# One decoder layer on one core: the write stage in another order, and the last attention units with four heads at once

## The chip, the cores and the metric

The kernel runs on one core of a Trainium2 chip. The metric is the time of one execution in device microseconds (us); the time of a kernel is the median of several executions. The core's engines run their own instruction lists side by side and wait for each other through semaphores: TensorE (PE in the rows; PEld is its weight load), VectorE (DVE), ScalarE (ACT), GpSimd (POOL) and SyncE (SP, which here only issues transfers). TensorE writes its results to PSUM, a small memory of eight banks; the other data lie in SBUF.

## What is computed

Three blocks, each followed by a layer normalisation of `x + block(x)`, on 2 sequences of 512 positions (1024 rows of 1024 features, float32): a causal self-attention with 32 heads, a block here called read, attention and write, and a feed-forward block with integer weights. The change lies in the end of the first block and in the write of the second. Cut to that:

```python
def rat_write(res, y, wod_w, wab_w, wab_b, du_w, du_b):
    o_d = y @ wod_w.T                    # 256 outputs and 8 "delta" columns
    A_B = y @ wab_w.T + wab_b            # 48 A, 48 B, 16 skip columns
    delta = softplus(o_d[..., H:] @ du_w.T + du_b)
    A_neg = -softplus(A_logit)
    A_bar = exp(delta * A_neg)
    B_bar = (A_bar - 1.0) / (A_neg - SSM_EPS) * B_proj
    return hs * [A_bar, 1] + out * [B_bar, delta * B_skip]

qkv_in = rat_read(hidden, ...)
hidden = rat_write(hidden, attention(qkv_in), attn weights)     # first write
g_in, u_in = rat_read(hidden, ...)                              # read
mlp_out = silu(g_in @ w0.T) * (u_in @ w1.T)                     # gate and up
hidden = rat_write(hidden, mlp_out, mlp weights)                # second write
x = layernorm(x + hidden)
```

## The kernel before

The program is a row of stages with a barrier between them. **Self-attention** handles the heads in eight groups of four (`over_groups`); a group has eight units of 128 query rows. For a unit TensorE makes the scores (`score_products`, L189, into `sa_S`), VectorE adds the mask and finds the extremes (L250), ScalarE takes exponentials (L240), GpSimd multiplies by the inverse sums (L357), TensorE turns the result (`turn_pair`, L206) and multiplies it with the values (`value_products`, L219). Turning lags one unit, the value products two. While a group runs, the projections of the next one stand between these steps ("beside"). In the last group there is nothing left to project from its fourth unit on; from there (`alone_from`) the scores are made for two heads at a time, the second two behind the value products.

**The write stage** (`cross_write`) handles the rows in four pairs of 128-row tiles, PAIRS = 4, numbered 0 to 3. Each pair has two writes, (0, p) with the attention's output and (1, p) with the gated output, so there are eight jobs; the table JOBS sets their order, and job k is its k-th entry. One job is:
- `products(k)` on TensorE: the columns of out, A, B, skip and delta in two PSUM banks W, eight matmuls for a first write, sixteen for a second one, and a bias product (L1424) that ends each tile. They wait until VectorE has used the W of the job before (`o_used`), those of a second write also until both halves of its gated input stand (`gated`).
- `front(k)`: ScalarE copies the delta columns, TensorE turns and multiplies them, ScalarE makes the parts of the two softplus.
- on VectorE `logs`, `coefficients`, `out_gain` (L1650, which frees W), `softplus`, `exponents`; then `exps(k)` on ScalarE; then `less_kept`, `less_one`, `weigh` (L1684) and `add_kept`, which adds the product to the residual (L1690 for a first write, L1694 for a second one).

Between a pair's two writes lie `read(p)` on TensorE (L1452, L1457), its statistics on VectorE and GpSimd, `norm(p)` on ScalarE, and the gate: eight steps `gate_up` on TensorE, each of four matmuls (eight records in the trace, L1477) into one of two PSUM banks GU0 and GU1 in turn; ScalarE lifts each bank with a copy and a SiLU (`silus`), and VectorE multiplies four steps at a time (`gates(p, 0)` and `gates(p, 1)`). After a second write come `final_stats(p)` on VectorE, a reciprocal root on GpSimd and `final(p)` on ScalarE, and SyncE stores the pair. GpSimd's queue adds the new residual to x with a transfer within SBUF that accumulates (`residual(p)`, L1839).

Each engine's order is written out by hand as a list of such calls: nothing is moved by a scheduler. The three functions of ScalarE's tables (logarithm, exponential, SiLU) are loaded by `front`, `exps` and `silus`, once per call.

Of the kernel before, what the change touches and what calls it, by code (L numbers as in the profile page):

```python
# [7 lines left out]
F32 = mybir.dt.float32  # L8
# [7 lines left out]
P = 128  # L16
# [587 lines left out]
def self_attention(nc, mem, sem, C, X, scratch, rope, kept):  # L604
# [4 lines left out]
    with ExitStack() as ctx:  # L609
# [51 lines left out]
        with nc.Block() as block:  # L661
# [83 lines left out]
            def _(pe):  # L745
# [122 lines left out]
            def _(dve):  # L868
# [26 lines left out]
                def group(g, r):  # L895
                    def aside(step, wanted):
# [4 lines left out]
                                 alone_from=UNITS if has_next(g, 1) else (len(PLAN) - LEAD) // 2, beside=aside)  # L901
# [430 lines left out]
def cross_write(nc, mem, sem, C, scratch, x2, inputs):  # L1332
# [5 lines left out]
    JOBS = ((0, 0), (0, 1), (0, 2), (1, 0), (0, 3), (1, 1), (1, 2), (1, 3))  # L1338
# [5 lines left out]
    with ExitStack() as ctx:  # L1344
# [14 lines left out]
        gain = sb("gain", [P, 2, HID, CH], F32)  # L1359
# [13 lines left out]

        residual_added = [sem(f"residual_added{p}") for p in range(PAIRS)]
        names = ("ones_made", "w_done", "low_t_ready", "a_ready", "low_turned", "low_ready", "delta_done", "logs_ready",
                 "o_used", "d_used", "prod_ready", "em_ready", "h_ready", "h_turned", "h_lifted", "read_done",
# [17 lines left out]

        def job_of(w, p):

            return JOBS.index((w, p))

        with nc.Block() as block:
# [10 lines left out]
            def _(pe):  # L1410
                def products(k):
# [3 lines left out]
                    else:  # L1415
                        pe.wait_ge(E["gated"], 2 * (p + 1))
                        y = mt[p % 2][:, :, :]
                    for j in range(2):
                        if k:
                            pe.wait_ge(E["o_used"], 2 * (k - 1) + j + 1)  # L1420
                        for c in range(YC[w]):
                            pe.matmul(W[:, j, 0:WIDE], y[:, c, j * P:(j + 1) * P], wod[w][:, c, :], start=(c == 0),
                                      stop=False)
                        pe.matmul(W[:, j, HID:HID + AB], ones[:, :], wab_b[w][:, :], start=False,  # L1424
                                  stop=True).then_inc(E["w_done"], 1)
# [42 lines left out]
                def gate_up(p, lo, hi):  # L1468
                    for m in range(lo, hi):
                        n = MC * p + m  # L1470
                        if n >= 2:
                            pe.wait_ge(E["gu_lifted"], n - 1)
                        for gu in range(2):
                            for kc in range(2):
                                if m == 0:
                                    pe.wait_ge(E["yn_lifted"], 4 * p + 2 * gu + kc + 1)
                                last = pe.matmul(GU[n % 2][:, gu, :], ctx_w[:, kc, gu, m * P:(m + 1) * P],  # L1477
# [3 lines left out]
                def front(k, p=None):  # L1481
                    products(k)
# [14 lines left out]
                front(4)  # L1497
                gate_up(1, 4, MC)
                read(2)
                front(5, 2)  # L1500
# [3 lines left out]
                front(6, 3)  # L1504
                gate_up(3, 0, MC)
                front(7)

            @block.scalar
            def _(act):
# [53 lines left out]
                def silus(p, lo, hi):  # L1563
# [5 lines left out]
                    for m in range(lo, hi):  # L1569
                        n = MC * p + m  # L1570
                        act.wait_ge(E["gu_done"], n + 1)
                        act.copy(mt[p % 2][:, m, :], GU[n % 2][:, 1, :])
                        act.activation(silu[:, m, :], GU[n % 2][:, 0, :], ACT.Silu).then_inc(E["gu_lifted"], 1)
# [15 lines left out]
                exps(2)  # L1589
                silus(0, 4, MC)  # L1590
                lift_h(1)
                norm(1)
                front(3, 1)
                silus(1, 0, 4)
                exps(3)
                front(4)
                silus(1, 4, MC)
                lift_h(2)
                final(0)
                norm(2)  # L1600
                exps(4)
# [5 lines left out]
                norm(3)  # L1607
                front(6, 3)
# [4 lines left out]
                front(7)  # L1613
                final(2)
                exps(7)
# [4 lines left out]
            def _(dve):  # L1620
                chain = Chain(dve, dve_order, len(JOBS) * (len(SERIES) + 15) + PAIRS * 3)
# [26 lines left out]
                def out_gain(k):  # L1648
                    for j in range(2):
                        dve.tensor_tensor(  # L1650
                            gain[:, j, :, :].rearrange("p (s r) c -> p s r c", r=RH),
# [18 lines left out]
                def less_kept(k):  # L1670
                    w, p = JOBS[k]
                    dve.wait_ge(E["o_used"], 2 * (k + 1))
                    res = x1[p] if w == 0 else h[p]
                    chain(dve.tensor_tensor(flat(gain)[:, :, 0:3], flat(gain)[:, :, 0:3], features(res)[:, :, 0:3],
# [8 lines left out]
                def weigh(k):  # L1683
                    chain(dve.tensor_tensor(rows_of(gain), rows_of(gain), rows_of(less), ALU.mult))  # L1684

                def add_kept(k):
                    w, p = JOBS[k]
                    x = x1[p][:, :, :].rearrange("p j d -> p (j d)")
# [3 lines left out]
                    else:  # L1692
                        dve.wait_ge(residual_added[p], 16)
# [20 lines left out]
                def final_stats(p):  # L1714
                    for j in range(2):
# [35 lines left out]
                gates(0, 1)  # L1751
                weigh(2)
                add_kept(2)
                read_stats(1)
# [3 lines left out]
                softplus(3)  # L1758
                exponents(3)
                gates(1, 0)  # L1760
# [3 lines left out]
                gates(1, 1)  # L1764
                add_kept(3)
                final_stats(0)
                logs(4)
                read_stats(2)
# [3 lines left out]
                exponents(4)  # L1772
                less_kept(4)
                less_one(4)
                weigh(4)
                add_kept(4)
# [3 lines left out]
                softplus(5)  # L1780
                exponents(5)
                gates(2, 0)
                less_kept(5)
                less_one(5)
                gates(2, 1)
                weigh(5)
                read_stats(3)
                add_kept(5)
                final_stats(1)
# [3 lines left out]
                softplus(6)  # L1793
                exponents(6)
                gates(3, 0)
                less_kept(6)
                less_one(6)
                gates(3, 1)
                weigh(6)
                add_kept(6)  # L1800
                final_stats(2)
# [4 lines left out]
                exponents(7)  # L1806
# [576 lines left out]
```

## Time and profile before

| | us |
|---|---|
| median of 3 runs (1650.09 to 1657.70) | 1655.64 |
| the profiled execution's own time | 1659.02 |
| its span, first to last instruction | 1656.3 |
| TensorE busy in it | 1460.7 (88%) |
| VectorE busy | 1026.2 (62%) |
| ScalarE busy | 669.9 (40%) |
| GpSimd busy | 361.2 (22%) |

A page of the profile gives busy shares over the whole span; what a change in one stage is worth is read from that stage alone. The granted clock is that of TensorE, as a share of its full speed: 1.00 is 2.4 GHz, 0.50 is 1.2 GHz, and a value between them is a mean over a stretch with both.

### The profile page before, as it was taken

The numbers are of one execution on the slowest core, as the hardware profiler recorded it, in microseconds if no ns is written. First come the engines' busy times: TensorE is split into PE (matmuls) and PEld (weight loads), VectorE is DVE, ScalarE is ACT, GpSimd is POOL, SyncE is SP. The second block draws the span as 40 slices with busy tenths as digits, with TensorE's granted clock in tenths as the row PEclk, the third lists the DMA queues.
The fourth block names the chain that finished last, engine by engine and source line by source line (L and its number), as shares of the span: only waits on it lengthen the run. The fifth ranks groups of instructions, "written<-read, shape, count | busy, mean of one in ns | idle before, by whom it ended". The sixth has DMA issues, their size and how long they took to land. (4 is left out here: it accounts for less than half of the span.)

```text
span 1656.3 us, 26012 instructions
## 1 busy us (share of the span) xinstructions
PE 1460.7 (88%) x8930; PEld 1112.7 (67%) x8930; DVE 1026.2 (62%) x2271; ACT 669.9 (40%) x1608; POOL 361.2 (22%) x494
## 2 busy tenths in 40 slices
PE   6999999999986999488877978729999999999984
PEld 4777777777755877355545656517787777777773
DVE  4465555555565455378867576466666676666657
ACT  4554555555442222266646546333212222222212
POOL 2454554555342222033310011000000000000004
PEclk9999999999967999689988989759999999999997
DMA  4110120110044543070002110042122221212207
GB/s 178 39 52 14 65 67 22 44 65 27 2 140 134 159 120 96 29 292 2 2 3 50 26 51 6 21 152 77 55 74 76 76 75 53 75 55 72 63 3 202
DMA packets 54156, 116.48 MB, mean 70 GB/s; under 512 B 7174, under 2 KB 29720, under 8 KB 53272
## 3 DMA queue, kind: packets, MB, share of 16 engines
q1 hardware_dynamic: 52312, 106.60, 19.2%
q0 software_dynamic: 1728, 8.39, 2.6%
q8 instruction: 67, 1.10, 0.3%
q14 instruction: 49, 0.40, 0.1%
HBM read 86.66 MB, written 24.12 MB: 67 GB/s over the span
## 5 line engine op out<-in xcount | busy, mean ns | idle before, releaser
L1979 PE MATMUL ffn_GU<-x2h,ffn_hi 128*128 128x512 f32 x704 | 278.7, 396 | 3.7 <-issue 3.7
L1979 PE MATMUL ffn_GU<-x2l,ffn_hi 128*128 128x512 f32 x704 | 276.2, 392 | 0.0
L357 POOL TENSOR_TENSOR sa_probs<-sa_probs,sa_inverse 128x128 f32<-128x128 f32 (+3 forms) x256 | 176.8, 720 | 216.5 <-DVE sa_inverse L309 215.7
L757 PE MATMUL sa_projected<-xh,wh 128*128 128x512 f32 x384 | 161.3, 420 | 17.0 <-DVE xl L871 12.1
L2088 ACT ACTIVATE ffn_gate<-ffn_GU,ffn_scales 128x512 f32<-128x512 f32 x44 | 30.4, 690 | 347.7 <-PE ffn_GU L1979 347.7
L240 ACT ACTIVATE sa_probs<-sa_S,sa_shift 128x128 f32<-128x128 f32 (+3 forms) x256 | 132.0, 525 | 67.0 <-DVE sa_shift L250 66.5
L1979 PEld LDWEIGHTS ffn_GU<-x2h,ffn_hi 128*128 128x128 f32 x704 | 133.2, 189 | 32.2 <-issue 3.9
L1995 PE MATMUL Y<-ffn_hi,ffn_hh 128*128 128x512 f32 x352 | 143.4, 407 | 12.2 <-DVE ffn_raw L2209 4.6
L757 PE MATMUL sa_projected<-xh,wl 128*128 128x512 f32 x384 | 153.9, 401 | 0.0
L757 PE MATMUL sa_projected<-xl,wh 128*128 128x512 f32 x384 | 153.6, 400 | 0.0
L1979 PEld LDWEIGHTS ffn_GU<-x2l,ffn_hi 128*128 128x128 f32 x704 | 133.2, 189 | 27.6
L231 DVE COPY sa_probs_t<-sa_T 128x128 f32<-128x128 f32 (+2 forms) x192 | 88.2, 486 | 96.4 <-PE sa_T L206 95.7
L250 DVE CUSTOM_DVE_ANT_0 sa_S<-sa_S,causal 128x128 f32<-128x128 f32 (+3 forms) x256 | 118.8, 520 | 36.7 <-PE sa_S L189 33.5
L1995 PE MATMUL Y<-ffn_hi,ffn_hl 128*128 128x512 f32 x352 | 140.6, 399 | 0.0
L1943 POOL DMA_DIRECT2D x_then_sums<-scratch_x x8 | 6.9, 866 | 519.0 <-DVE x_then_sums L2199 519.0
L2173 DVE TENSOR_TENSOR x_then_sums<-x_then_sums,Y 128x1024 f32<-128x1024 f32 x72 | 87.1, 1220 | 37.5 <-PE Y L1995 37.5
L757 PEld LDWEIGHTS sa_projected<-xh,wh 128*128 128x128 f32 x384 | 72.9, 190 | 47.8 <-issue 27.2
L206 PE MATMUL sa_T<-ident,sa_probs 128*128 128x128 f32 x640 | 98.0, 285 | 7.3 <-DVE sa_probs_t L231 6.1
L206 PEld LDWEIGHTS sa_T<-ident,sa_probs 128*128 128x128 f32 x640 | 80.2, 146 | 26.6 <-issue 10.3
L2158 DVE SCALAR_TENSOR_TENSOR ffn_h<-ffn_GU,ffn_scales,ffn_gate 128x512 f32<-128x512 f32 x44 | 33.0, 751 | 94.1 <-ACT ffn_gate L2088 94.1
L1995 PEld LDWEIGHTS Y<-ffn_hi,ffn_hh 128*128 128x128 f32 x352 | 66.9, 190 | 34.4 <-DVE x_then_sums L2173 7.1
L757 PEld LDWEIGHTS sa_projected<-xl,wh 128*128 128x128 f32 x384 | 73.2, 191 | 19.7 <-issue 3.8
(268 smaller groups left out, 2892.1 us busy)
## 6 DMA issues: line engine op xcount, KB each, us to landing
ffn_raw<-in_ffn SPq DMA_DIRECT2D x66, 512.0 KB, 3.7
raw_weights<-in_wqkv SPq DMA_DIRECT2D x24, 512.5 KB, 4.4
raw_weights<-in_wo SPq DMA_DIRECT2D x8, 512.0 KB, 5.8
scratch_x<-raw_weights SPq DMA_DIRECT2D x8, 512.0 KB, 3.3
x_pair<-scratch_x SPq DMA_DIRECT2D x4, 1024.0 KB
x_pair<-x_then_sums POOLq DMA_DIRECT2D x4, 1024.0 KB, 7.1
scratch_x<-x_then_sums SPq DMA_DIRECT2D x4, 1024.0 KB, 4.0
x_then_sums<-scratch_x POOLq DMA_DIRECT2D x8, 512.0 KB, 6.9
```

What stands on the lines that cost most here:

```text
L206: last = pe.transpose(A.T[:, j % 2, kc, :], A.probs[:, u % RING, j, kc * P:(kc + 1) * P], C.ident[:, :])
L231: eng_copy(A.probs_t[:, u % RING, j, 0:n, :], A.T[:, j % 2, 0:n, :]).then_inc(A.lifted_s if lifted_by_scalar(j) else A.lifted_v, 1)
L240: act.activation(A.probs[:, s % RING, j, 0:n], A.S[:, j, 0:n], ACT.Exp, bias=A.shift[:, s % RING, j:j + 1], scale=-1.0, accum_out=A.sums[: ...
L250: dve.tensor_tensor_reduce(A.S[:, j, 0:n], A.S[:, j, 0:n], C.causal[:, SEQ - n:SEQ], -scale, FAR, ALU.add, ALU.min, accum_out=A.shift[:, s ...
L357: last = pool.tensor_tensor(p, p, A.inverse[:, u % RING, j:j + 1].broadcast_to((P, n)), ALU.mult)
L757: last = pe.matmul(bank[:, :], w[:, m, c, :], x[:, c, at], start=(k == 0), stop=(k == len(terms) - 1), skip_group_check=True)
L1943: pool.dma_start(acc[:, t, :], scratch["x2"][t], accum_op=ALU.add).then_inc(x2_added[t], 16)
L1979: last = pe.matmul(bank, w[s][m][:, c * P:(c + 1) * P], x[:, c, at], start=(n == 0), stop=(n == len(terms) - 1))
L1995: last = pe.matmul(Y[t % 2][:, at], h[:, s, t * P:(t + 1) * P], w[s][2][:, at], start=(n == 0), stop=(n == len(terms) - 1))
L2088: act.activation(gate[:, pos % 2, :], G[th], ACT.Silu, scale=scales[:, s, 0:1]).then_inc(gate_ready, 1)
L2158: dve.scalar_tensor_tensor(hf[:, pos % 2, :], U[th], scales[:, s, 1:2], gate[:, pos % 2, :], ALU.mult, ALU.mult).then_inc(h_ready, 1)
L2173: dve.tensor_tensor(acc[:, t, :], acc[:, t, :], Y[t % 2][:, :], ALU.add).then_inc(added, 1)
```

## The change

Five edits, the first in the self-attention, the others in the write stage.

1. `alone_from` is UNITS always: the last group's units make the scores of all four heads at once, as all others do.
2. JOBS puts the first write of pair 3 ahead of the second write of pair 0, and the lists of TensorE, ScalarE, VectorE and GpSimd follow: job 3 is now (0, 3), job 4 is (1, 0). `read(2)` and `read(3)` move between the two halves of the gate of pairs 1 and 2.
3. The products of a second write are made in two parts: the first four chunks need only the first half of the gated input, the other four the second.
4. In the last pair the gate steps 2, 3, 6 and 7 use the two PSUM banks T instead of GU, so that four banks go round, and `silus(3)` is one call of eight steps with `exps(6)` and `final(1)` behind it.
5. For pairs 0 to 2 the sum `x + gain` of a second write is no longer made by VectorE but by an accumulating transfer on GpSimd's queue (`add_gain`). `gain` becomes two buffers; VectorE waits for the transfer in `final_stats(p)` and before a buffer is used again. `final_stats(p)` moves behind `softplus` of the next job, that of pair 2 behind `exponents(7)`.

```diff
                     fused_tensor(pe, A, sets[r], sets[1 - r], C, g,
-                                 alone_from=UNITS if has_next(g, 1) else (len(PLAN) - LEAD) // 2,
+                                 alone_from=UNITS,
...
-    JOBS = ((0, 0), (0, 1), (0, 2), (1, 0), (0, 3), (1, 1), (1, 2), (1, 3))
+    JOBS = ((0, 0), (0, 1), (0, 2), (0, 3), (1, 0), (1, 1), (1, 2), (1, 3))
...
-        gain = sb("gain", [P, 2, HID, CH], F32)
+        gains = [sb(f"gain{r}", [P, 2, HID, CH], F32) for r in range(2)]
...
+        def gate_bank(p, m):
+
+            if p == PAIRS - 1 and m % 4 >= 2:
+                return T[:, m % 2, :].rearrange("p (g t) -> p g t", g=2)
+            return GU[m % 2][:, :, :]
+
+        def lifted_first(p, m):
+
+            if p == PAIRS - 1 and m >= 2:
+                return MC * p + max(m - 3, 0)
+            return MC * p + m - 1
...
-                def products(k):
+                def products(k, part, parts):
...
-                        pe.wait_ge(E["gated"], 2 * (p + 1))
+                        pe.wait_ge(E["gated"], 2 * p + part + 1)
...
-                        for c in range(YC[w]):
+                        for c in range(part * YC[w] // parts, (part + 1) * YC[w] // parts):
...
-                            pe.wait_ge(E["gu_lifted"], n - 1)
+                            pe.wait_ge(E["gu_lifted"], lifted_first(p, m))
...
-                gate_up(0, 0, MC)
+                gate_up(0, 0, 4)
+                front(3)
+                gate_up(0, 4, MC)
                 read(1)
-                front(3, 1)
+                products(4, 0, 2)
+                front(4, 1, 2)
                 gate_up(1, 0, 4)
...
+                silus(3, 0, MC)
+                exps(6)
                 final(1)
-                silus(3, 0, 4)
-                exps(6)
-                silus(3, 4, MC)
                 front(7)
...
                 def out_gain(k):
+                    if k >= 2 and JOBS[k - 2][0] == 1:
+                        dve.wait_ge(gain_added[JOBS[k - 2][1]], 16)
...
                 def weigh(k):
+                    w, p = JOBS[k]
+                    if w == 1:
+                        dve.wait_ge(residual_added[p], 16)
...
+                    if w == 1:
+                        dve.sem_inc(E["weighed"], 1)
...
                 def final_stats(p):
+                    if p < PAIRS - 1:
+                        dve.wait_ge(gain_added[p], 16)
...
+                def add_gain(p):
+                    pool.wait_ge(E["weighed"], p + 1)
+                    pool.dma_start(x1[p][:, :, :].rearrange("p j d -> p (j d)"), rows_of(gains[job_of(1, p) % 2]),
+                                   accum_op=ALU.add).then_inc(gain_added[p], 16)
```

How the order moves, at three places. First TensorE in the write stage, from the gate of pair 0 to the products of job 3 or 4 (GU is the gate, `x_then_sums` on L1452 is the read, `W<-wod,y_all` a first write's products, `W<-wod,mt` a second one's). Before:

```order
L1477 MATMUL GU<-ynt,ctx_w 128x256 x32
L1452 MATMUL T<-ident,x_then_sums 128x128 x16
L1457 MATMUL read_out<-read_w,ht 128x64 x8
L1457 MATMUL T<-read_w,ht 128x64 x8
L1422 MATMUL W<-wod,mt 128x376 x8
L1424 MATMUL W<-wab_b,ones 128x112
```

After:

```order
L1493 MATMUL GU<-ynt,ctx_w 128x256 x16
L1436 MATMUL W<-wod,y_all 128x376 x4
L1439 MATMUL W<-wab_b,ones 128x112
L1436 MATMUL W<-wod,y_all 128x376 x4
L1439 MATMUL W<-wab_b,ones 128x112
L1447 MATMUL DL<-ident,low_t 8x128 x2
L1454 MATMUL DL<-du,low 128x256 x2
L1493 MATMUL GU<-ynt,ctx_w 128x256 x16
L1467 MATMUL T<-ident,x_then_sums 128x128 x16
L1472 MATMUL read_out<-read_w,ht 128x64 x8
L1472 MATMUL T<-read_w,ht 128x64 x8
L1436 MATMUL W<-wod,mt 128x376 x12
```

The whole of a first write's TensorE work now stands between the two halves of the first gate, and of the second write's matmuls twelve run before the first bias product: all eight of part one and four of part two.

Next VectorE, from the second half of the gate of pair 2 to the next job's logarithms (`mt<-mt,silu` is `gates`, `gain<-gain,one_less_exp` is `weigh`, `stats_w` is `final_stats`, `stats_r` the read's statistics). Before:

```order
L1711 TENSOR_TENSOR mt<-mt,silu 128x1024
L1684 TENSOR_TENSOR gain<-gain,one_less_exp 128x2048
L1701 BN_STATS stats_r<-read_out 128x6 x2
L1705 BN_AGGR mv_r<-stats_r 128x2 x2
L1701 BN_STATS stats_r<-T 128x6 x2
L1705 BN_AGGR mv_r<-stats_r 128x2 x2
L1694 TENSOR_TENSOR x_pair<-x_pair,gain 128x2048
L1717 BN_STATS stats_w<-x_pair 128x6 x4
L1721 BN_AGGR mv_w<-stats_w 128x2 x2
L1626 TENSOR_SCALAR log_ratio<-a_log 128x96
```

After:

```order
L1731 BN_STATS stats_r<-T 128x6 x2
L1735 BN_AGGR mv_r<-stats_r 128x2 x2
L1741 TENSOR_TENSOR mt<-mt,silu 128x1024
L1712 TENSOR_TENSOR gain<-gain,one_less_exp 128x2048
L1647 TENSOR_SCALAR log_ratio<-a_log 128x96
```

The addition to `x_pair` is gone from VectorE, the read's statistics stand ahead of the gate's second half, and `stats_w` follows later, behind the next `softplus`.

Last TensorE in the last group of the self-attention, from its fourth unit on (`sa_S` are scores, `sa_T` turned parts, `sa_O` value products). Before:

```order
L189 MATMUL sa_S<-kh,qh 128x512 x2
L189 MATMUL sa_S<-kh,ql 128x512 x2
L189 MATMUL sa_S<-kl,qh 128x512 x2
L206 MATMUL sa_T<-ident,sa_probs 128x128 x6
L219 MATMUL sa_O<-sa_probs_t,v 32x128 x8
L189 MATMUL sa_S<-kh,qh 128x512 x2
L189 MATMUL sa_S<-kh,ql 128x512 x2
L189 MATMUL sa_S<-kl,qh 128x512 x2
L206 MATMUL sa_T<-ident,sa_probs 128x128 x6
```

After:

```order
L189 MATMUL sa_S<-kh,qh 128x512 x4
L189 MATMUL sa_S<-kh,ql 128x512 x4
L189 MATMUL sa_S<-kl,qh 128x512 x4
L206 MATMUL sa_T<-ident,sa_probs 128x128 x6
L219 MATMUL sa_O<-sa_probs_t,v 32x128 x8
L206 MATMUL sa_T<-ident,sa_probs 128x128 x6
```

Each of the five units has one set of scores with four heads in place of two sets with two.

## Rows read from the trace of the kernel before

**Rows 1.** Busy time in a stretch: the write stage (window, length, busy, clock, DMA).

```profile
839.00:1103.00 264.00, 190.61 (x753) 132.87 (x754) 172.01 (x264) 131.78 (x241) 21.37 (x57) 0.83 0.12 32
```

**Rows 2.** Who waited for whom, write stage: us in total, times, longest.

```profile
ACT low_t L1515 <- PE W L1424: 37.3, 7, 13.2
DVE mt L1711 <- ACT silu L1573: 37.2, 7, 9.6
DVE log_ratio L1626 <- ACT coef L1520: 31.4, 5, 10.3
...
PE W L1422 <- DVE gain L1650: 18.6, 3, 9.8
```

**Rows 3.** TensorE in order of time: start, duration, what, idle before and releaser.

```profile
888.90 0.47 PE L1424 MATMUL W<-wab_b,ones 1*128 1x112 f32 x2
...
896.73 7.17 PE L1477 MATMUL GU<-ynt,ctx_w 128*128 128x256 f32 x32 [0.89 <-ACT silu L1573]
...
940.90 2.69 PE L1422 MATMUL W<-wod,y_all 128*128 128x376 f32 x8
...
946.64 0.47 PE L1424 MATMUL W<-wab_b,ones 1*128 1x112 f32 x2
...
962.31 1.95 PE L1457 MATMUL T<-read_w,ht 128*128 128x64 f32 x16
974.06 8.31 PE L1422 MATMUL W<-wod,mt 128*128 128x376 f32 x16 [9.80 <-DVE gain L1650]
...
987.96 0.47 PE L1424 MATMUL W<-wab_b,ones 1*128 1x112 f32 x2
...
1014.69 5.32 PE L1422 MATMUL W<-wod,mt 128*128 128x376 f32 x16 [2.08 <-DVE mt L1711]
...
1025.59 0.47 PE L1424 MATMUL W<-wab_b,ones 1*128 1x112 f32 x2
...
1028.81 3.72 PE L1477 MATMUL GU<-ynt,ctx_w 128*128 128x256 f32 x16
1035.83 10.01 PE L1477 MATMUL GU<-ynt,ctx_w 128*128 128x256 f32 x32 [3.29 <-ACT silu L1573]
1049.46 6.57 PE L1477 MATMUL GU<-ynt,ctx_w 128*128 128x256 f32 x16 [3.62 <-ACT silu L1573]
...
1070.70 0.47 PE L1424 MATMUL W<-wab_b,ones 1*128 1x112 f32 x2
```

**Rows 4.** ScalarE in order of time, two places of the write stage.

```profile
905.52 1.28 ACT L1564 ACT_TABLE_LOAD   x1
...
947.44 0.17 ACT L1515 COPY low_t<-W 128x16 f32<-128x16 f32 x1
```

**Rows 5.** VectorE in order of time, the last two groups of the write stage.

```profile
1090.86 2.47 DVE L1717 BATCH_NORM_STATS2 stats_w<-x_pair 128x6 f32<-128x512 f32 x4
1093.47 0.28 DVE L1721 BATCH_NORM_AGGREGATE mv_w<-stats_w 128x2 f32<-128x12 f32 x2
```

**Rows 6.** Groups by line, write stage: a second write's additions (busy, mean ns).

```profile
L1694 DVE TENSOR_TENSOR x_pair<-x_pair,gain 128x2048 f32<-128x2048 f32 x4 | 9.1, 2281 | 0.1
```

**Rows 7.** The tile of the pairs' sums: its accumulating transfers, issue to landing.

```profile
DMA to landing us min/median/max: 7.0/7.1/7.2
```

**Rows 8.** Busy time in three stretches, columns as in rows 1.

```profile
988.40:1026.10 37.70, 33.93 (x164) 25.38 (x164) 24.95 (x41) 22.07 (x45) 5.45 (x12) 1.00 0.12 25
1030.00:1057.00 27.00, 19.11 (x60) 14.88 (x58) 12.04 (x16) 15.84 (x28) 0.00 (x0) 0.75 0.10 39
472.00:500.00 28.00, 24.64 (x181) 16.81 (x183) 15.26 (x54) 10.35 (x38) 12.24 (x18) 0.50 0.19 58
```

**Rows 9.** TensorE in order of time: scores of four heads, and of two.

```profile
435.17 0.50 PE L189 MATMUL sa_S<-kh,qh 32*128 32x512 f32 x4
...
463.50 0.50 PE L189 MATMUL sa_S<-kh,qh 32*128 32x512 f32 x2
```

**Rows 10.** The line of the scores alone, last five units (busy PE, PEld, clock).

```profile
463.40:495.00 31.60, 11.33 (x60) 6.80 (x60) 0.63 0.33 117
```

More of the change, by code:

```diff
@@ L1476, in gate_up, with front @@
                                     pe.wait_ge(E["yn_lifted"], 4 * p + 2 * gu + kc + 1)
-                                last = pe.matmul(GU[n % 2][:, gu, :], ctx_w[:, kc, gu, m * P:(m + 1) * P],
+                                last = pe.matmul(to[:, gu, :], ctx_w[:, kc, gu, m * P:(m + 1) * P],
                                                  ynt[:, 2 * gu + kc, :], start=(kc == 0), stop=(kc == 1))
                         last.then_inc(E["gu_done"], 1)
-                def front(k, p=None):
-                    products(k)
+                def front(k, p=None, parts=1):
+                    products(k, parts - 1, parts)
                     if p is not None:
@@ L1492, in _ @@
                 front(2, 0)
[L1493 removed]
+                gate_up(0, 0, 4)
+                front(3)
+                gate_up(0, 4, MC)
                 read(1)
[L1495 removed]
+                products(4, 0, 2)
+                front(4, 1, 2)
                 gate_up(1, 0, 4)
[L1497 removed]
+                read(2)
                 gate_up(1, 4, MC)
[L1499 to L1500 removed]
+                products(5, 0, 2)
+                front(5, 2, 2)
                 gate_up(2, 0, 4)
@@ L1503, in _ @@
                 gate_up(2, 4, MC)
-                front(6, 3)
+                products(6, 0, 2)
+                front(6, 3, 2)
                 gate_up(3, 0, MC)
-                front(7)
+                products(7, 0, 2)
+                front(7, parts=2)
             @block.scalar
@@ L1592, in _ @@
                 norm(1)
-                front(3, 1)
+                exps(3)
+                front(4, 1)
                 silus(1, 0, 4)
-                exps(3)
-                front(4)
+                lift_h(2)
+                exps(4)
                 silus(1, 4, MC)
-                lift_h(2)
-                final(0)
                 norm(2)
-                exps(4)
                 front(5, 2)
@@ L1607, in _ @@
                 norm(3)
+                final(0)
                 front(6, 3)
+                silus(3, 0, MC)
+                exps(6)
                 final(1)
-                silus(3, 0, 4)
-                exps(6)
-                silus(3, 4, MC)
                 front(7)
+                exps(7)
                 final(2)
-                exps(7)
                 final(3)
@@ L1673, in less_kept @@
                     res = x1[p] if w == 0 else h[p]
+                    gain = gains[k % 2]
                     chain(dve.tensor_tensor(flat(gain)[:, :, 0:3], flat(gain)[:, :, 0:3], features(res)[:, :, 0:3],
@@ L1780, in _ @@
                 softplus(5)
+                final_stats(0)
                 exponents(5)
@@ L1793, in _ @@
                 softplus(6)
+                final_stats(1)
                 exponents(6)
@@ L1806, in _ @@
                 exponents(7)
+                final_stats(2)
                 less_kept(7)
@@ L1843, in _ @@
                 residual(1)
+                residual(2)
                 read_rstd(1)
-                residual(2)
+                residual(3)
+                read_rstd(2)
+                add_gain(0)
+                read_rstd(3)
                 final_rstd(0)
-                read_rstd(2)
-                residual(3)
-                read_rstd(3)
+                add_gain(1)
                 final_rstd(1)
+                add_gain(2)
                 final_rstd(2)
```

48 lines of the change are left out of this document (24 added, 24 removed).

## The prediction, made before the changed kernel ran

> **What bounds the kernel now.** I read busy time by stage first, then the waits of the write stage, then TensorE's instructions there in order of time. The write stage is the loosest part of the kernel: 264 us, of which TensorE is busy 190.6 and VectorE 172.0, at a mean granted clock of 0.83 [rows 1]. Neither engine is the bound; they wait for each other [rows 2]. VectorE waits 37.2 us for ScalarE's SiLU before the gate products and 31.4 us for the first parts of a job's logarithms; ScalarE waits 37.3 us for W, and TensorE 18.6 us for VectorE to free W. So the reader should follow when each job's products are done ("W ends", the bias product of its second tile): every chain of a job starts there. In the trace of before W ends at 889.4 (third first write), 988.4, 1026.1 and 1071.2 (the last job) [rows 3] (start of an L1424 row plus its 0.47), and the last statistics end at 1093.75 [rows 5].
>
> **The new order of the write stage, from W end to W end.** Up to the first half of the first gate nothing moves; four steps took 7.17 us, so the half that begins at 896.73 ends at about 900.3 [rows 3].
> - *Job 3, now the last first write.* W is free by then, and its products take 6.2 us (940.90 to 947.1 for the same form): W ends at 906.5. ScalarE has its table loaded at 905.52 + 1.28 = 906.8 [rows 4]. From the copy that follows such a load (947.44) to the end of the next read (962.31 + 1.95 = 964.3) the kernel before does what the new one does here, turn, delta products, four gate steps, read: 16.8 us. So 923.6.
> - *Job 4, second write of pair 0.* Its products take 11.4 us when nothing holds them (1014.69 to 1026.1). W ends at 935.0. Adding up VectorE's list, it is some 3.5 us late for this job's logarithms, but TensorE wants `out_gain` of job 4 only at the next products, 24 us later: that costs nothing.
> - *Jobs 5 and 6.* Before, 988.4 to 1026.1 is one round of just the new shape: turn, four gate steps, read, four gate steps, products. It took 37.6 us, 2.1 of them TensorE's wait for the gate's second half at 1014.69. In two parts the first sixteen records, 5.3 us, cover that wait, so a round is 35.5, two are 71.0, and W ends at 1006.0. That makes TensorE the bound of these rounds (33.9 of 37.7 busy at clock 1.00 [rows 8]); VectorE has 25.0 of work in one and loses 2.3 of it.
> - *Job 7.* Before, this took 45.1 us: the gate waits 3.29 us for ScalarE, then 3.62 us behind `exps(6)`, and runs slowly (10.01 us for four steps against 7.17). With four banks TensorE can run four steps ahead while ScalarE is still at its logarithms, and `exps(6)` and `final(1)` stand behind. So 2.75 us from W end to the first step (1026.06 to 1028.81), eight steps of 1.79 us, 14.3, and products of 11.4 without the 2 us wait: 28.4. W ends at 1034.4.
> - *The tail.* From there to the last statistics were 22.6 us (1071.2 to 1093.75); `final_stats(2)` now stands inside it and adds 2.9 (1090.86 to 1093.75) [rows 5]. End at 1059.9.
>
> The stage gains 1093.75 - 1059.9 = 33.9 us. Steps of T's banks are counted like those of GU. What follows the stage waits for the last pair's store in either version.
>
> **The sums added by a transfer.** Three additions of 2.28 us leave VectorE [rows 6]. I count them at nothing, since TensorE sets the rounds; without that cover they would be worth up to 6.8. The transfer of a gain is not in the trace; its nearest row is the accumulating transfer of the residual, same size, same queue, SBUF to SBUF: 7.0 to 7.2 us [rows 7]. Its wait stands in `final_stats(p)`, with `exponents` of the next job queued behind it on VectorE and ScalarE's `exps` waiting for those. From `weigh` to that wait VectorE's list takes about 16.7 us for pairs 0 and 1 (8 of them waiting for W) and 14.2 for pair 2, so 7.2 is covered by about 9 and 7. Bounds: nothing, and 7 us for pair 2 if the landing doubled; I take nothing. On GpSimd `read_rstd(3)` is queued behind `add_gain(0)`, but it wants a read that ends some 20 us later. The new waits for the residual and for a gain buffer meet transfers that landed long before.
>
> **The last attention group.** Scores of four heads take as long as scores of two: 0.50 us for the first records of either [rows 9]. The five units' scores are 11.3 us in ten sets [rows 10], so five sets, 5.7 us, go, in a stretch where TensorE is busy 24.6 of 28 us [rows 8]. Against this, all four exponentials of a unit must now be done before the next unit's scores. Following the waits with the durations at clock 0.50, which these rows show, I get 4.9 us; with those at 1.00 it would be 9. Bounds 0 and 9; I take 5, as the clock there is 0.50.
>
> **The clock.** The round 988.4 to 1026.1 ran at 1.00 (2.4 GHz) though TensorE paused in it; 1030 to 1057, with pauses of 3.3 and 3.6 us, shows 0.75, a mix with 1.2 GHz [rows 8]. The Trainium skill, "TensorE: Matmul & The Clock Gate", section "A second HAM failure mode: psum-queue depth-cycling", warns that a kernel that cycles through PSUM banks pauses shortly and often, and that its clock goes down and up again. By that rule the new rounds, where two banks alternate, would each lose some of their 35.5 us; by the row they don't. The sum goes by the row; the rule's case is the second rival.
>
> **Sum.** 33.9 + 5 = 38.9. Against the profiled execution: span 1656.3 - 38.9 = 1617.4, its own time 1659.0 - 38.9 = 1620.1. The median shown, 1655.64, lies 3.4 below the profiled execution, so I give 1617.
>
> **Rivals.**
> 1. *Part of it doesn't do what it says.* The first half of the products stands behind the last gate step, so that it may find the gate's second half ready no earlier; then 2.1 us stay in three rounds, 6.3, and the attention's 5 may be eaten by the wait for all exponentials. For: before, one row shows that wait as only 2.08. Against: VectorE's gate product needs about 2 us after the last lift, and 5.3 us of products now lie beside it. Time 1617 + 11 = 1628.
> 2. *Spells at 1.2 GHz in the new rounds.* For: in the old last pair four gate steps took 10.01 instead of 7.17 and the first sixteen records of products 8.31 (after a wait of 9.8) instead of 5.32, 5.8 us for a pair. Against: those spells followed pauses of over 3 us, and none of that length is left in the sum. Four pairs: 23, so 1623 to 1640.
> 3. *The low clock as the rule, slower than before.* From 906 to 1034 TensorE is busy nine tenths, 115 us at 2.4 GHz; each of them costs one more at 1.2. The gain of 39 is gone when a third of that runs low, and the kernel is 0.5% slower from 47 us (two fifths) on; all of it would give 1732. Before, the stage's mean of 0.83 means that a third of its time was low, but mostly where TensorE stood still.
> 4. *The transfers land late.* Past 9 us (pairs 0 and 1) VectorE waits, which TensorE's rounds would cover; past 7 (pair 2) the end moves. Doubled: 7, so 1624. Against: four transfers alike in rows 7.
>
> **How the numbers follow.** Forecast (1611 to 1623) 0.58; rival 1 (1623 to 1628) 0.12; rival 2 (1623 to 1640) 0.15; rival 4 0.03; more than forecast, with the attention's 9 and cover that VectorE's 6.8 us lend, 0.04; low clock for a quarter to two fifths (1646 to 1664) 0.05; slower (above 1664) 0.03. The range leaves out the last two, half of the one above the forecast and the upper end of rival 2: 1609 to 1636. Within 0.5% of 1655.6 means 1647.4 to 1663.9, about what a measurement of this kernel can tell from no change. Faster 0.92, same 0.05, slower 0.03.
>
> **What would show it.** In the profile after: the write stage (from its first products to its last statistics) 34 us shorter, rounds of 35 to 36 us between the last bias products of jobs 4, 5 and 6, about 28 before that of job 7; no wait of TensorE for the gate product over 1 us; eight gate steps of the last pair in one piece of 14 to 15 us; transfers of the gain landing in about 7 us and no idle time of VectorE before `stats_w` that a transfer ended; clock near 1.00 from 915 to 1034. In the attention: ten score sets become five, end of the group 5 us earlier. A clock below 0.9 there, rounds over 38 us, or ScalarE found late in its longer list (`silus(3)` in one piece) would make it wrong.

## The result, and the profile after

The changed kernel takes 1613.2 us (median of 4 runs, 1611.88 to 1614.84), the kernel before 1654.6 in the runs beside it (1650.09 to 1657.7): ratio 0.9755, 95% interval 0.9737 to 0.9774, 41.4 us faster. The forecast was 1617, range 1609 to 1636. The profiled execution of after has a span of 1612.8 us (its own time 1614.84) against 1656.3 before: 43.5 less. The write stage, from the end of W of job 2 to the last statistics, went from 204.4 to 171.1 us, 33.3 less (forecast 33.9). The last attention group, from the first scores of its unit 3 to its last value product, went from 40.9 to 31.5, 9.4 less (forecast 5). What lies outside of the two accounts for the last 0.8.

Busy time in stretches of after (window, length, then busy time and count of PE, PEld, DVE, ACT and POOL, the granted clock, DMA share, GB/s): the write stage, which answers to [rows 1]; its rounds from 906 to 1030; the attention group, for the last of [rows 8] and [rows 10].

```profile
830.00:1060.00 230.00, 178.77 (x753) 126.57 (x754) 165.08 (x261) 129.50 (x240) 31.65 (x58) 0.86 0.21 51
906.00:1030.00 124.00, 116.70 (x546) 86.71 (x544) 84.14 (x139) 79.70 (x156) 19.00 (x36) 0.99 0.23 55
463.50:495.00 31.50, 19.36 (x246) 14.13 (x246) 20.51 (x73) 15.44 (x53) 15.08 (x20) 0.89 0.29 99
```

The window that holds the stage's 753 matmul records is 34 us shorter. From the W end of job 2 to the last statistics, first before:

```profile
889.40:1093.80 204.40, 152.25 (x632) 109.75 (x632) 135.34 (x207) 106.65 (x201) 15.76 (x39) 0.86 0.12 31
```

And after:

```profile
879.80:1050.80 171.00, 140.57 (x632) 103.62 (x632) 128.42 (x204) 104.89 (x200) 26.44 (x42) 0.92 0.23 55
```

Of the 33.3 us saved, 11.7 are TensorE's own time on the same 632 records, at a mean clock of 0.92 instead of 0.86; the other two thirds are time in which it stood still. In the rounds TensorE is busy 116.7 of 124 us, at clock 0.99: it is the bound there, as foreseen. The waits of the stage (us in total, times, longest), against [rows 2]:

```profile
DVE log_ratio L1647 <- ACT coef L1541: 29.3, 4, 10.3
ACT low_t L1536 <- PE W L1439: 27.6, 7, 7.4
...
PE W L1436 <- DVE gain L1673: 8.8, 2, 5.1
...
DVE mt L1741 <- ACT silu L1595: 7.0, 4, 3.2
```

The gate product's wait for SiLU fell from 37.2 to 7.0 and TensorE's for `gain` from 18.6 to 8.8: the wait of 9.8 is gone, the two that are left stand ahead of job 2's W end. VectorE still waits 29.3 for the first parts of the logarithms; that is slack behind TensorE. TensorE in order of time (start, duration, what, idle before), which answers to [rows 3]:

```profile
879.29 0.47 PE L1439 MATMUL W<-wab_b,ones 1*128 1x112 f32 x2
...
896.42 0.47 PE L1439 MATMUL W<-wab_b,ones 1*128 1x112 f32 x2
...
899.73 10.10 PE L1493 MATMUL GU<-ynt,ctx_w 128*128 128x256 f32 x32
...
926.41 0.47 PE L1439 MATMUL W<-wab_b,ones 1*128 1x112 f32 x2
...
961.70 0.47 PE L1439 MATMUL W<-wab_b,ones 1*128 1x112 f32 x2
...
996.98 0.47 PE L1439 MATMUL W<-wab_b,ones 1*128 1x112 f32 x2
...
1000.20 3.72 PE L1493 MATMUL GU<-ynt,ctx_w 128*128 128x256 f32 x16
1003.75 3.62 PE L1493 MATMUL T<-ynt,ctx_w 128*128 128x256 f32 x16
1007.21 3.62 PE L1493 MATMUL GU<-ynt,ctx_w 128*128 128x256 f32 x16
1010.66 3.62 PE L1493 MATMUL T<-ynt,ctx_w 128*128 128x256 f32 x16
1014.11 7.74 PE L1436 MATMUL W<-wod,mt 128*128 128x376 f32 x24
...
1024.91 0.47 PE L1439 MATMUL W<-wab_b,ones 1*128 1x112 f32 x2
```

The bias products give the W ends: jobs 2 to 7 at 879.8, 896.9, 926.9, 962.2, 997.5 and 1025.4. The eight gate steps of the last pair stand in one piece, and the 24 product records follow without a pause. VectorE at the end of the stage, for [rows 5]:

```profile
1026.19 0.21 DVE L1647 TENSOR_SCALAR log_ratio<-a_log 128x96 f32<-128x96 f32 x1 [3.47 <-ACT coef L1541]
...
1036.63 2.47 DVE L1749 BATCH_NORM_STATS2 stats_w<-x_pair 128x6 f32<-128x512 f32 x4
...
1047.92 2.47 DVE L1749 BATCH_NORM_STATS2 stats_w<-x_pair 128x6 f32<-128x512 f32 x4
1050.54 0.28 DVE L1753 BATCH_NORM_AGGREGATE mv_w<-stats_w 128x2 f32<-128x12 f32 x2
```

The statistics at 1036.63 are those of pair 2, whose sum a transfer adds, and no idle time stands before them. The transfers of the stage (issue, count, KB each, median us to landing), for [rows 7]:

```profile
x_pair<-x_then_sums POOLq DMA_DIRECT2D x4, 1024.0 KB, 7.1
...
x_pair<-gain POOLq DMA_DIRECT2D x3, 1024.0 KB, 7.7
```

### The profile page after: what moved, and what is told of

It reads as the page before. It is cut to its first block and busy times, and to the rows that moved or that the text cites. A ratio compares the mean times of both kernels' runs of the same rounds, so it can differ in the third digit from the quotient of the medians.

```text
span 1612.8 us, 26012 instructions
## 1 busy us (share of the span) xinstructions
PE 1441.0 (89%) x8930; PEld 1101.1 (68%) x8930; DVE 1018.5 (63%) x2268; ACT 667.5 (41%) x1607; POOL 371.7 (23%) x497
## 5 line engine op out<-in xcount | busy, mean ns | idle before, releaser
L250 DVE CUSTOM_DVE_ANT_0 sa_S<-sa_S,causal 128x128 f32<-128x128 f32 (+3 forms) x256 | 118.5, 520 | 31.9 <-PE sa_S L189 29.1
L206 PE MATMUL sa_T<-ident,sa_probs 128*128 128x128 f32 x640 | 94.2, 277 | 10.1 <-DVE sa_probs_t L231 6.5
L240 ACT ACTIVATE xa_probs<-xa_S,xa_shift 128x128 f32<-128x128 f32 (+3 forms) x128 | 66.5, 526 | 50.7 <-DVE xa_shift L250 39.9
```

Source lines behind the costliest of these rows:

```text
L206: last = pe.transpose(A.T[:, j % 2, kc, :], A.probs[:, u % RING, j, kc * P:(kc + 1) * P], C.ident[:, :])
L240: act.activation(A.probs[:, s % RING, j, 0:n], A.S[:, j, 0:n], ACT.Exp, bias=A.shift[:, s % RING, j:j + 1], scale=-1.0, accum_out=A.sums[: ...
L250: dve.tensor_tensor_reduce(A.S[:, j, 0:n], A.S[:, j, 0:n], C.causal[:, SEQ - n:SEQ], -scale, FAR, ALU.add, ALU.min, accum_out=A.shift[:, s ...
```

## The experiments

Theory: the order of the jobs makes TensorE the bound of the write stage, the parts of the change take away single waits that are left, and the attention adds its own. Rivals: the clock made the difference; one part alone carries it; VectorE or a transfer is a second bound just below. The runs are named by the numbers of their headings. Each kernel was timed over 5 rounds beside the kernel before; its ratio is to be held against 0.9755. "Stage" is the time from the W end of job 2 to the last statistics, "group" that from the first scores of unit 3 to the last value product. Before the group, and between it and the write stage, nothing is changed, yet single executions differ there by several us (from the first product of `Wo` to the W end of job 2, 373 to 383), so traces are compared within stretches.

### 1 and 2. The attention alone, and all but the attention

```diff
-alone_from=UNITS if has_next(g, 1) else (len(PLAN) - LEAD) // 2,
+alone_from=UNITS,
```

The first kernel is before with this edit (two places); the second is after without it.

> The kernel before with nothing changed but the lone units of the last attention group, which take four heads at a time. Theory (the term of 5 us was too small because the low clock of this stretch belongs to the form of the work in pairs of heads): the traces of before and after differ by 40.9 - 31.5 = 9.4 us from the first scores of the group's unit 3 to its last value product, so 1654.6 - 9.4 = 1645 us, with a granted clock of 0.85 or more from 463 to 495. Rival (the prediction's term: five score sets saved in a stretch at clock 0.50): 5 us, 1650, with the clock still near 0.50; then the other 4.4 us in the trace of after were one execution's luck.

> The kernel after with the lone units of the last attention group back at two heads at a time. Theory: 9.4 us come back, 1613.2 + 9.4 = 1622.6, and the granted clock in that group is near 0.50 again. Rival: 5 us, 1618. If the sum of this and of the kernel before with that edit alone is not about zero, the two stages are coupled (through the clock or through transfers under way).

Measured: 1643.6, ratio 0.9933 (0.9905 to 0.9961), 11.1 us less than before; and 1621.3, ratio 0.9796 (0.9763 to 0.9829), 8.1 more than after. The first interval, 6.5 to 15.7 us, leaves the prediction's 5 out; the second overlaps that of after and doesn't. The attention alone (11.1) and all but the attention (33.3) add up to 44.4, 3 more than both together, which the intervals allow. The group takes 31.5 us in the first and 39.9 in the second, at these clocks (columns as above; the first fence is of the kernel with the attention alone):

```profile
463.50:495.00 31.50, 19.44 (x250) 14.12 (x246) 20.60 (x74) 15.44 (x53) 15.08 (x20) 0.89 0.28 97
```

All but the attention:

```profile
463.50:495.00 31.50, 23.58 (x197) 16.16 (x189) 18.74 (x70) 14.39 (x50) 14.15 (x19) 0.70 0.26 88
```

The second clock is 0.70, not near 0.50 as expected. The prediction's 5 was too small. How much of it is the clock, the traces of all kernels tell, below under 10.

### 3. The products in one piece

```diff
-pe.wait_ge(E["gated"], 2 * p + part + 1)
+pe.wait_ge(E["gated"], 2 * (p + 1))
-products(5, 0, 2)
-front(5, 2, 2)
+front(5, 2)
```

(jobs 4, 6 and 7 alike)

> The kernel after with the products of the second writes in one piece behind the whole gate, as in the kernel before. Theory (the prediction's): 2.1 us of TensorE's wait for the gate product come back in each round, for jobs 5, 6 and 7, perhaps for job 4 too: 6.3 to 8.4 us, 1619.5 to 1621.6, with waits of TensorE for the gate product near 2 us in the trace. Rival (the wait is taken up elsewhere in a round, since VectorE and ScalarE then have more room): under 2 us, 1613 to 1615.

Measured: 1624.49, ratio 0.98 (0.9768 to 0.9833), 11.3 more than after by the medians, 7.4 by the ratios, whose intervals overlap; in its trace the stage takes 179.7, 8.6 more. TensorE's waits and three places of its list:

```profile
PE W L1436 <- DVE mt L1737: 6.1, 3, 2.1
```

```profile
955.51 7.01 PE L1436 MATMUL W<-wod,mt 128*128 128x376 f32 x16 [2.01 <-DVE mt L1737]
...
994.76 5.32 PE L1436 MATMUL W<-wod,mt 128*128 128x376 f32 x16 [2.01 <-DVE mt L1737]
...
1025.04 5.32 PE L1436 MATMUL W<-wod,mt 128*128 128x376 f32 x16 [2.08 <-DVE mt L1737]
```

Three waits of 2.0 to 2.1 us, none for job 4: the prediction's 2.1 per round, 6.1 of the 8.6. Another 1.7 stands in the first of these rounds: its sixteen records took 7.01 instead of 5.32, part of them at 1.2 GHz (the clock was 0.58 from 956 to 960), and the round 39.2 instead of 35.3. The last 0.8 is spread over the three and has no cause shown.

### 4. Two gate banks, and where exps(6) stands (with 7 and 8)

```diff
-if p == PAIRS - 1 and m % 4 >= 2:
+if p == PAIRS and m % 4 >= 2:
```

(the same in `lifted_first`; no pair then uses T). The seventh kernel keeps the four banks and moves ScalarE's `exps(6)`; the eighth does both:

```diff
-silus(3, 0, MC)
-exps(6)
+silus(3, 0, 4)
+exps(6)
+silus(3, 4, MC)
```

> The kernel after with two gate banks for the last pair instead of four, the order unchanged. Theory (the prediction's): the third gate step waits again for ScalarE, which is at its logarithms: 3.3 us (the wait in the trace of before), 1616.5. Rival A: a pause of that length brings a spell of the low clock with it, as in the last pair before (5.8 us for a pair): 9 us, 1622. Rival B: the wait is gone anyway by the new order, since the steps of one piece run ahead of exps(6): 0 to 1 us, 1614.

> The kernel after with ScalarE's exps of job 6 back between the two halves of the last pair's lifts, as in the kernel before; four gate banks kept. Theory (the order of ScalarE's list carried most of the gain of job 7's stretch, and the banks are its alternative): TensorE runs ahead into the free banks, and only the gate product of the second half comes late: about 2 us, 1615. Rival (the banks don't hide a change of tables): 6 us or more, 1619 and up.

> As the kernel with ScalarE's exps of job 6 between the two halves of the last pair's lifts, but with two gate banks instead of four. Theory: the seventh gate step waits for the lift of the fifth, which stands behind exps and a table load on each side: TensorE's products begin 7 to 8 us later than in after, 1621, and up to 1626 where the pause brings a spell of the low clock. Rival (two banks were enough in any order, as the kernel with two banks and the new order suggested with 3 us more): 3 to 5 us, 1617.

Measured:

| gate banks | exps(6) | time, us | ratio (95%) | stage, us |
|---|---|---|---|---|
| four (after) | behind the lifts | 1613.2 | 0.9755 (0.9737 to 0.9774) | 171.1 |
| two | behind the lifts | 1616.28 | 0.9763 (0.9733 to 0.9793) | 171.9 |
| four | between them | 1615.73 | 0.9751 (0.9732 to 0.977) | 172.5 |
| two | between them | 1624.2 | 0.9806 (0.9789 to 0.9822) | 179.3 |

Either edit alone costs nothing that the ratios can tell; both together cost 8 us. Job 7's stretch itself took 27.9, 29.1, 27.9 and 36.1 us in these four traces; the other differences of the stage lie in jobs 4 and 5. With two banks in the new order TensorE loses a single wait:

```profile
1005.96 3.72 PE L1493 MATMUL GU<-ynt,ctx_w 128*128 128x256 f32 x16
1010.57 10.63 PE L1493 MATMUL GU<-ynt,ctx_w 128*128 128x256 f32 x48 [0.89 <-ACT silu L1595]
```

With `exps(6)` between and two banks, TensorE stands still once and then runs slowly:

```profile
1006.26 7.17 PE L1493 MATMUL GU<-ynt,ctx_w 128*128 128x256 f32 x32 [0.89 <-ACT silu L1595]
1017.27 6.62 PE L1493 MATMUL GU<-ynt,ctx_w 128*128 128x256 f32 x16 [3.83 <-ACT silu L1595]
```

After a pause of 3.83 us sixteen records take 6.62 instead of 3.62: the 3.62 us pause of [rows 3] again, and what followed it. The 3.29 us pause doesn't come back in any of them. With four banks and the same place of `exps(6)` VectorE's second gate product comes late, as its row says, but the first half of the products covers it:

```profile
1019.95 1.23 DVE L1742 TENSOR_TENSOR mt<-mt,silu 128x1024 f32<-128x1024 f32 x1 [3.15 <-ACT silu L1595]
```

So by its trace rival B holds for the fourth kernel (its median, 3 us above after, would fit the theory as well, but no pause of 3.3 us is there), and the theory for the eighth; for the seventh less was lost than the 2 us expected. For this pause the banks and ScalarE's order are two ways to the same gain, and the change does both.

### 5. The sums by VectorE again

```diff
 weigh(4)
+add_kept(4)
 logs(5)
...
-add_gain(0)
```

(pairs 1 and 2 alike; the waits on `gain_added` go with the transfers)

> The kernel after with the three sums of pairs 0 to 2 added by VectorE again, each directly behind its weigh; no transfer of a gain. Theory (the prediction counted these edits at nothing): in the trace of after VectorE stands idle for 7.8 us before the logarithms of jobs 5 and 6 and for 3.5 us before those of job 7, so each addition of 2.3 us falls into time in which it waits for W: ratio to before as for after, 0.9755, 1613 us, within 1.5. Rival (VectorE is the hidden second bound): 6.8 us more, 1620.

Measured: 1615.39, ratio 0.9758 (0.9739 to 0.9776): no difference. VectorE's wait before the logarithms shows where the addition fell:

```profile
991.27 2.29 DVE L1722 TENSOR_TENSOR x_pair<-x_pair,gain 128x2048 f32<-128x2048 f32 x1
...
998.97 0.21 DVE L1647 TENSOR_SCALAR log_ratio<-a_log 128x96 f32<-128x96 f32 x1 [5.41 <-ACT coef L1541]
...
1023.51 2.29 DVE L1722 TENSOR_TENSOR x_pair<-x_pair,gain 128x2048 f32<-128x2048 f32 x1
...
1026.89 0.21 DVE L1647 TENSOR_SCALAR log_ratio<-a_log 128x96 f32<-128x96 f32 x1 [1.09 <-ACT coef L1541]
```

5.41 where after has 7.8, 1.09 where it has 3.47: each addition took its length from a wait. The stage takes 172.6, 1.5 more; all of that lies in jobs 4 and 5.

### 6. The transfers held back

```diff
 pool.wait_ge(E["weighed"], p + 1)
+for i in range(2):
+    pool.dma_start(spare, gains[...]).then_inc(E["spare_done"], 16)
+    pool.wait_ge(E["spare_done"], 16 * (2 * p + i + 1))
 pool.dma_start(x1[p], gains[...], accum_op=ALU.add)...
```

> The kernel after with each transfer of a gain held back by two transfers of the same size, one after the other, to a spare buffer. A landing then comes some 21 to 24 us after its weigh instead of 7 to 8. Theory (the prediction's covers of 9 and 7 us): for pair 2 the statistics of the tail wait from 13.9 us after weigh on, so 7.5 to 10 us are added at the end; for pairs 0 and 1 VectorE waits 3 to 7 us in the round, and TensorE, which wants out_gain of the job only at its next products, covers that: 1621 to 1623. Rival A (the covers are larger than thought): under 3 us, 1613 to 1616. Rival B (VectorE's wait delays the gate products or exps as well, in each round): 15 to 25 us, 1628 to 1638.

Measured: 1620.25, ratio 0.9795 (0.9779 to 0.9812), 7 more than after; the stage takes 175.1, 4.0 more. The transfers, and the statistics that wait:

```profile
spare<-gain POOLq DMA_DIRECT2D x6, 1024.0 KB, 4.6
x_pair<-gain POOLq DMA_DIRECT2D x3, 1024.0 KB, 7.0
```

```profile
971.33 2.47 DVE L1750 BATCH_NORM_STATS2 stats_w<-x_pair 128x6 f32<-128x512 f32 x4 [0.65 <-DMA x_pair<-gain]
...
1008.25 2.47 DVE L1750 BATCH_NORM_STATS2 stats_w<-x_pair 128x6 f32<-128x512 f32 x4 [2.26 <-DMA x_pair<-gain]
...
1019.57 2.29 DVE L1713 TENSOR_TENSOR gain<-gain,one_less_exp 128x2048 f32<-128x2048 f32 x1
...
1039.76 2.47 DVE L1750 BATCH_NORM_STATS2 stats_w<-x_pair 128x6 f32<-128x512 f32 x4 [3.00 <-DMA x_pair<-gain]
```

A plain copy of the same size lands in 4.6 us, not 7, so the hold was shorter than planned: the statistics of pair 2 begin 17.9 us after `weigh` (1039.76 - 1021.86), having waited 3.0 instead of the 7.5 to 10 expected. The cover was thus 14.9 us from `weigh` on; the prediction had 14.2. The waits of pairs 0 and 1, 0.65 and 2.26, left the rounds of jobs 5 and 6 at 35.3: TensorE covers them. Job 7's stretch took 0.9 longer, which with the 3.0 makes the 4.0. The median moved by more, within what the two intervals allow. Neither rival fits.

### 9. Four heads for the first units, two for the last

```diff
-alone_from=UNITS,
+alone_from=UNITS if has_next(g, 1) else 6,
```

(two places)

> The kernel after with four heads at a time for the lone units 3, 4 and 5 of the last attention group and two at a time for units 6 and 7 again. From the first scores of unit 3 to the last value product the traces show 31.5 us with four heads and 38.8 to 40.9 with two. Theory A (each unit in pairs of heads costs its share in score sets and short waits): two units of five bring back two fifths of 7.3 to 9.4, so 34.4 to 35.3 us here. Theory B (the clock decides: it came back at unit 4 in the kernels with four heads and fell again and again in those with two): units 6 and 7 in pairs cost their two score sets, 2.3 us at full clock, and the clock stays near 1.00, 33.8 us; or it falls again in unit 6, and then more than 36. Time between 1615 and 1619 in any case.

Measured: 1616.01, ratio 0.978 (0.9763 to 0.9797); the group takes 34.5 us. (The 38.8 in the expectation left out the last product's 1.08; from end to end two heads take 39.2 to 40.9.) It fits theory A's sum. Theory B, that the clock stays or the group takes more than 36, fits less: the clock was 0.88 from 463.5 to 484 us and 0.78 from there to the group's end. But kernels with four heads throughout took up to 34.8, so this run can't confirm theory A either.

### 10. The order alone

The kernel after with the edits of 2, 3, 4 and 5 together.

> The new order of jobs and of each engine's list alone: products in one piece, two gate banks, sums added by VectorE, lone units with two heads, all else as in the kernel after. Theory (the parts add up): 1613 for the kernel after, plus 8 to 9 for the attention, 9 for the products in one piece, 1 to 3 for the banks, 0 for the sums: 1631 to 1634, so that the order alone is worth 21 to 23 us of the 41. Rival (the order needs the other parts, since each of them covers a wait that the order makes): 1640 or more.

Measured: 1632.61, ratio 0.9878 (0.9861 to 0.9896); the stage takes 182.6. By stretches, the 171.1 of after, plus 8.6 for one piece, 1.2 for two banks and nothing for VectorE's sums, is 180.9; the 1.7 that is left is the first half of job 7's products, sixteen records in 7.01 instead of 5.32 behind a wait of 2.08. So the parts add up but for that spell, and the order alone is worth 21.8 of the stage's 33.3 us. TensorE is busy 145.2 us of the stage there, 7 less than before, so the clock has its share in that as well; about two thirds are waits that are gone.

The group's length over all traces, with the clock from 463.5 to 495, splits the attention's gain in two, as far as one trace of each kernel can tell:

| heads at a time | kernels | clock | group, us |
|---|---|---|---|
| two | before, 2, 10 | 0.63, 0.70, 0.68 | 40.9, 39.9, 39.2 |
| four | after, 1, 6 | 0.89 | 31.5 |
| four | 4, 5, 7, 8 | 0.78, 0.78, 0.79, 0.78 | 33.9, 33.4, 33.9, 33.3 |
| four | 3 | 0.68 | 34.8 |

At about the same clock (run 3 against runs 10 and 2) four heads save 4.4 to 5.1 us; the rest, up to 3.3, comes with a higher clock, which four heads mostly had and two never. The row of before:

```profile
463.50:495.00 31.50, 27.47 (x209) 18.49 (x208) 19.10 (x68) 13.95 (x48) 14.35 (x20) 0.63 0.33 116
```

The row of the kernel with the products in one piece, whose attention is that of after:

```profile
463.50:495.00 31.50, 24.14 (x237) 17.50 (x234) 21.05 (x74) 15.04 (x53) 15.40 (x21) 0.68 0.32 110
```

From the group's own start to its end the same work keeps TensorE busy 26.7 us there (462.7 to 497.5, clock 0.71) and 21.8 in after (461.0 to 492.5, clock 0.89).

## Why the prediction was right, and where it was not

**What bounds the stage, and the sum of it.** From W end to W end, us:

| to the end of | predicted | measured in after |
|---|---|---|
| job 3 | 17.1 | 17.1 |
| job 4 | 28.5 | 30.0 |
| job 5, job 6 | 35.5 each | 35.3 each |
| job 7 | 28.4 | 27.9 |
| last statistics | 25.5 | 25.4 |

That the rounds are TensorE's was right: waits of VectorE of up to 2.3 us (run 6) don't change those of jobs 5 and 6. At their beginning it was not the whole account.

**Job 4 was mis-sized by 1.5.** The prediction took 16.8 us from ScalarE's copy to the end of the read from a place of before whose four gate steps already ran in part at 1.2 GHz:

```profile
949.60 8.77 PE L1477 MATMUL GU<-ynt,ctx_w 128*128 128x256 f32 x32
```

Here the four steps (32 records, the row at 899.73) took 10.10 us. But a higher clock there would have saved little. In runs 5 and 7 these steps ran at 2.4 GHz: job 4 took 27.4 us, and job 5 behind it 39.4. In runs 2 and 4 job 4 took 28.4 and 28.5, job 5 then 36.3 and 36.4. In run 5 TensorE waits for ScalarE's copy of job 4's W, and a spell at the low clock follows:

```profile
926.25 0.38 PE L1447 MATMUL DL<-ident,low_t 128*8 128x128 f32 x2 [1.84 <-ACT low_t L1536]
...
929.08 9.49 PE L1493 MATMUL GU<-ynt,ctx_w 128*128 128x256 f32 x32
```

That copy starts 30.0 to 30.2 us after the W end of job 3 in all ten traces with the new order, whether TensorE ends job 4 after 27.4 us or after 30.0. ScalarE does `norm(1)` and `exps(3)` before it, and in run 5 `norm(1)` waits for the statistics of a read that VectorE, busy without a pause, begins 1.7 us after TensorE has made it. So two terms failed here: the length of the spell, which set the 30.0 of after, and VectorE's lateness, "that costs nothing", which the prediction followed to `out_gain` alone and which sets the pace where the spell is missing. Jobs 4 and 5 together were forecast at 64.0, took 65.3 in after, and nowhere less than 64.7. What started the spells was not shown.

**The products in two parts** were priced at 2.1 us in three rounds. Taken away, they cost three waits of 2.0 to 2.1, and 8.6 in the stage, partly because the records behind one of them ran at the low clock. Rival 1, that the wait would stay, is refuted by the 24 records without a pause.

**Job 7's size was right, its cause only in part.** The prediction gave the stretch to the four banks, with `exps(6)` and `final(1)` behind as a second reason. Of the two pauses of before, the first, 3.29 us, came from `final(1)`, which stood in ScalarE's list between the logarithms and the first lift:

```profile
1031.43 2.37 ACT L1578 ACTIVATE x_then_sums<-x_pair,shift_w,rstd_w 128x1024 f32<-128x1024 f32 x2
```

3.29 less its 2.37 is the 0.9 that runs 4 and 8 show in that place, with two banks and `final(1)` behind the lifts. No run puts it back, so this is read from the rows and not tried. For the second pause, 3.62 us, runs 4, 7 and 8 show that each of the two, banks or `exps(6)` behind, is enough. The banks by themselves brought 1.2 us in this stretch.

**The sums by a transfer** were counted at nothing, with a cover of 7 us behind a landing of 7.2 for pair 2. Runs 5 and 6 show both: a ratio of 0.9758, and a cover of 14.9 in all for pair 2, 16.4 for pairs 0 and 1 (16.7 in the prediction). The gains landed in 7.7 us (median) where 7.0 to 7.2 was expected.

**The attention was mis-sized: 5 against 9.4 in the traces.** The failing step is the choice of the clock: "I take 5, as the clock there is 0.50". 4.9 was the walk at the low clock and 9 that at the full one, its upper bound, which the trace just passes. The clock of before was not a property of the place: the four-head form ran at 0.68 to 0.89, in all eight traces above the 0.63 of before. At about the same clock the difference is 4.4 to 5.1, near the walk at the low clock. The 4.4 that were missing here are most of the 4.6 between the sum, 38.9, and the 43.5 by which the span fell; in the stage, job 4's 1.5 was in part offset by stretches that came out shorter.

**The clock in the rounds.** [rows 8] carried the forecast that the new rounds stay at 2.4 GHz, and after shows 0.99 from 906 to 1030. The Trainium skill, "TensorE: Matmul & The Clock Gate", section "A second HAM failure mode: psum-queue depth-cycling", tells of a kernel that cycles through PSUM banks and in which TensorE idles so often between its groups of matmuls that its clock goes down and up. The trace does not agree in the rounds: with two banks in turn the waits for a bank were 0.9 us at most, and the clock stayed. Ahead of the rounds it fell, in the gate of pair 0 (the row at 899.73), though from 880 to 899 TensorE never waited longer than 0.9 us. So what rival 2 had against itself, that such spells follow pauses of over 3 us, held for the rows it named and not for all: the row at 949.60 of before has no such pause ahead of it either. Other spells came behind longer pauses: 3.83 us in run 8, and some 2.0 us once of three times in run 3 and twice of three in run 10. What brings the clock down and back, here and in the attention group, was not tried apart; that stays open.

## What to carry to other kernels

Follow one resource that every job needs (here W) from end to end and price each segment by the nearest segment of the same shape; five of six were right to within 2% here, and the sixth was 5% off, where a spell at the low clock met an engine whose lateness had been counted at nothing. When a change does two things for the same wait, undo them one at a time and then together, since each alone may look worthless; and look in the rows for a third thing that moved with them, as `final(1)` here. Don't take a stretch's granted clock as given when its instructions are regrouped: give the term at both levels, and let the range span both.

## What the runs showed of the hardware

A transfer from SBUF to SBUF that adds to its target took 7.0 to 7.7 us (medians) to land for 1 MB, a plain copy of the same size on the same queue 4.6. And the same instructions of one stretch, in kernels that differ only hundreds of us later, ran at a mean granted clock between 0.68 and 0.89 from one kernel's trace to another's, worth 3.3 us of 31.5.
